# Transformer block, fp32: the output bias moves from TensorE and ScalarE to VectorE

**Profile.** One profiled execution on the slowest core, in us unless ns is written; L12 is line 12 of the kernel. 1 busy time (PEld: TensorE's weight loads), 2 busy tenths in 40 slices (PEclk: granted clock), 3 DMA queues, 4 the chain that ended last, 5 costly groups with the idle time before them and its releaser, 6 DMA issues.

```text
span 942.7 us, 18837 instructions
## 1 busy us (share of the span) xinstructions
PE 875.6 (93%) x6928; PEld 590.2 (63%) x6928; DVE 642.0 (68%) x1304; ACT 525.0 (56%) x909; POOL 320.1 (34%) x534
## 2 busy tenths in 40 slices
PE   3899799998999999999999999999999999998996
PEld 3755254453556676766666676666565656688996
DVE  5667868668787676767776776767768685356653
ACT  2332655655756555655756555655657575744443
POOL 2006523123233333424232332433242333345444
PEclk9877989999999999999999999999999999999999
DMA  3637352343423332232323322222121222121100
GB/s 111 207 104 257 125 197 82 106 133 116 129 84 118 93 108 63 75 120 86 126 74 109 103 84 71 86 64 75 54 85 54 69 70 69 36 64 52 47 13 23
DMA packets 79309, 88.20 MB, mean 94 GB/s; under 512 B 12786, under 2 KB 61555, under 8 KB 79219
## 3 DMA queue, kind: packets, MB, share of 16 engines
q1 hardware_dynamic: 79218, 87.00, 29.2%
HBM read 48.43 MB, written 38.01 MB: 92 GB/s over the span
## 4 chain that ended last, share of the span: by engine, by line
PE 69%; DVE 12%; ACT 9%; issue 5%; POOL 3%; DMA 1%; SPq 1%; POOLq 0%; DVEq 0%; ACTq 0%
PE Rp L597 23%; PE Vp L730 13%; PE Rp L712 10%; PE Rp L674 8%; PE Rp L689 8%; ACT Pt L872 5%; DVE m L1037 5%; PE Rp L699 4%; ACT work L857 1%; DVE st L953 1%; POOL hh_lo L1173 1%; POOL rs L1145 1%; DVE work L965 1%; DVE work L1025 1%; DVE hw L1022 1%
## 5 line engine op out<-in xcount | busy, mean ns | idle before, releaser
L1037 DVE TENSOR_REDUCE m<-Rp 128x2 f32<-128x1024 f32 (+3 forms) x344 | 338.9, 1000 | 95.4 <-PE Rp L689 60.3
L872 ACT ACTIVATE Pt<-Rp 128x1024 f32<-128x1024 f32 (+2 forms) x352 | 292.3, 838 | 101.5 <-PE Rp L712 97.6
L730 PE MATMUL Vp<-Pt,Vg 128*32 128x512 f32 (+3 forms) x1536 | 171.2, 510 | 3.5 <-POOL Pt L1161 2.8
L712 PE MATMUL Rp<-Qs,Ks 50*128 50x512 f32 (+3 forms) x768 | 167.7, 441 | 6.2 <-DVE m L1037 3.4
L689 PE MATMUL Rp<-Ks,Qs 48*128 48x512 f32 (+3 forms) x768 | 148.4, 384 | 25.7 <-DVE m L1037 8.7
L712 PEld LDWEIGHTS Rp<-Qs,Ks 50*128 50x128 f32 x768 | 71.5, 186 | 149.2 <-issue 84.2
L1173 POOL TENSOR_TENSOR hh_lo<-work,hh_hi 128x256 fp32r<-128x256 f32 x128 | 93.6, 741 | 87.5 <-ACT hh_hi L801 87.3
L1022 DVE SCALAR_TENSOR_TENSOR hw<-work,Rp 128x256 f32<-128x256 f32 x128 | 53.8, 420 | 91.2 <-ACT work L842 80.2
L1158 POOL TENSOR_TENSOR spare_p<-spare_p 1x1 f32<-1x1 f32 x128 | 24.1, 188 | 265.4 <-ACT Pt L872 240.3
L597 PE MATMUL Rp<-nT_hi,w_hi 128*128 128x256 f32 x512 | 109.0, 294 | 0.0
L689 PEld LDWEIGHTS Rp<-Ks,Qs 48*128 48x128 f32 x768 | 75.7, 192 | 51.7 <-ACT Pt L872 21.9
(11 more groups left out here) (116 smaller groups left out, 1303.6 us busy)
## 6 DMA issues: line engine op xcount, KB each, us to landing
Qs<-qk_scratch SPq DMA_DIRECT2D x136, 96.0 KB, 2.3
Ks<-qk_scratch SPq DMA_DIRECT2D x136, 96.0 KB, 2.2
o_scratch<-On SPq DMA_DIRECT2D x32, 256.0 KB, 2.9
qk_scratch<-qk_hi SPq DMA_DIRECT2D x28, 256.0 KB, 3.2
qk_scratch<-qk_hi SPq DMA_DIRECT2D x12, 512.0 KB, 2.8
qk_scratch<-qk_lo SPq DMA_DIRECT2D x24, 256.0 KB, 3.2
work<-in_x SPq DMA_DIRECT2D x21, 256.0 KB, 2.9
work<-o_scratch SPq DMA_DIRECT2D x32, 128.0 KB
```

The source lines that it names most:

```text
L712: mm = nc.tensor.matmul(pair("score", 2 * s + p, t)[:, half, at:at + n], Ks[par][lo:lo + 50, pp, kb * P:(kb + 1) * P], Qs[par][lo:lo + 50, ...
L730: mm = nc.tensor.matmul(Vp[32 * h:32 * h + 32, CH - n:CH], Vg[par][:, kb, h, :], Pt[:, s % 2, h, 0:n], start=(kb == 0), stop=(kb == 4 * c ...
L872: nc.scalar.activation(Pt[:, s % 2, 2 * p:2 * p + 2, 0:n], pair("score", 2 * s + p, t)[:, :, 0:n], ACT.Exp, scale=SCALE).then_inc(exp_done, 1)
L1037: nc.vector.tensor_reduce(dst[:, 2 * p:2 * p + 2], pair("max", k, t)[:, :, 0:w], AX.X, ALU.max, negate=True)\
```

**Timings so far.**

- time, median of 3 runs: 945.15 us (945.1 to 950.38)
- profiled execution: its time, its span: 944.83 us, 942.7 us
- TensorE matmul busy: 875.6 us, 93%
- VectorE busy: 642.0 us, 68%
- ScalarE busy: 525.0 us, 56%
- GpSimd busy: 320.1 us, 34%
- chain that ended last, by engine: PE 69%, DVE 12%, ACT 9%, issue 5%, POOL 3%

**Reference program.**

```python
# x: (4, 1024, 256), 16 heads of 16
def attn(x, Wq, Wk, Wv, Wo, bo):
    q, k, v = heads(x @ Wq.T), heads(x @ Wk.T), heads(x @ Wv.T)
    scores = einsum('bhqd,bhkd->bhqk', q, k) / 4.0
    attn = softmax(where(causal, scores, -inf))
    out = einsum('bhqk,bhkd->bhqd', attn, v).transpose(0, 2, 1, 3).reshape(B, S, D)
    return out @ Wo.T + bo                      # bo: (256,)

def ffn(x, W1, W2, W3):
    hidden = fwht(silu(x @ W1.T) * (x @ W3.T))  # Walsh-Hadamard over 1024
    return hidden @ W2.T

x = x + layernorm(attn(layernorm(x), Wq, Wk, Wv, Wo, bo))
x = x + layernorm(ffn(layernorm(x), W1, W2, W3))
```

**Change tried.** The bias is read from memory once into a tile of 128 partitions, each with the whole row. VectorE adds that tile, repeated over the two halves, as it reads the projection out of PSUM and writes `an`. The four bias matmuls of a tile, ScalarE's copy, the bias's two parts and the matrix of ones are gone. What is left of the start-up waits is counted anew.

```diff
-        bo_r = [sb(f"bo_{n}", [P, D], F32R) for n in ("hi", "lo")]
-        ones = sb("ones", [P, P], F32R)
+        bias = sb("bias", [P, D])
...
-                             (bo_row, bo.rearrange("(o n) -> o n", o=1))):
+                             (bias[:], bo.rearrange("(o n) -> o n", o=1).to_broadcast([P, D]))):
...
-                    split_products(half, oT, wo, slice(i * P, (i + 1) * P), slice(0, D), KC, stop=False)
-                    for n in range(2):
-                        mm = nc.tensor.matmul(half, ones[:], bo_r[n][:], start=False, stop=(n == 1))
+                    mm = split_products(half, oT, wo, slice(i * P, (i + 1) * P), slice(0, D), KC)
...
-                elif kind == "attn":
-                    act.wait_ge(c_attn, after(c_attn, c + 1))
-                    act.wait_ge(c_x1, after(c_x1, c))
-                    copy(an, halves).then_inc(c_raw, 1)
...
-            copy(bo_r[0][0:1, :], bo_row).then_inc(hi_set, 1)
...
+                elif kind == "attn":
+                    dve.wait_ge(c_attn, after(c_attn, c + 1))
+                    dve.wait_ge(c_x1, after(c_x1, c))
+                    nc.vector.tensor_tensor(an, halves, bias[:].rearrange("p (o d) -> p o d", o=1).to_broadcast([P, 2, D]), ALU.add)\
+                      .then_inc(c_raw, 1)
...
-            nc.vector.memset(ones[:].bitcast(F32), 1.0)
-            for n in range(2):
-                nc.vector.memset(bo_r[n][:].bitcast(F32), 0.0)
...
-                                (wv[1][:], raw_v, wv[0][:]), (bo_r[1][0:1, :], bo_row, bo_r[0][0:1, :]),
+                                (wv[1][:], raw_v, wv[0][:]),
...
-            split(4)
```

More of the change, by code:

```diff
@@ L292, in block @@
         raw_q, raw_k, raw_v = (raw[:, i * 512:(i + 1) * 512].rearrange("p (k n) -> p k n", k=KC) for i in range(3))
-        hadF, upF, bo_row = On[:, 0, 0:P], On[:, 0, P:2 * P], On[0:1, 1, 0:D]
+        hadF, upF = On[:, 0, 0:P], On[:, 0, P:2 * P]
         raw_wo = raw[:, 1536:2048].rearrange("p (k n) -> p k n", k=KC)
@@ L786, in bodies @@
                     pe.wait_ge(w2_set, 1)
-                    pe.wait_ge(lo_set, 5)
+                    pe.wait_ge(lo_set, 4)
                     pe.wait_ge(w13_set, 3)
```

**Forecast.** TensorE was taken to bound the kernel's middle, with the last four stages running through VectorE, ScalarE and GpSimd. Sum: 945.15 - 5.6 - 0.3 + 0.5 - 1.1 = 938.6 us, range 935.0 to 943.0 us.

**Effect.** The changed kernel took 934.97 us (median of 4 runs, 934.89 to 937.89), and the kernel before 945.37 us (median of 4, 945.1 to 950.38). The profiled execution took 934.89 us, its span 932.9 us.

The account below looks back on a forecast made before the run.

Parts of the forecast that it names:

- the TensorE time of the bias matmuls: Mid-kernel, four bias matmuls per query tile stand in TensorE's chain, 0.47 us; removing them over twelve stages saves 5.6 us.
- VectorE's added work: One add per query tile, 0.69 us, mostly inside VectorE's 1.64 us idle gap before a maximum; charged 0.5 us in all.
- ScalarE's lost copy: A 0.60 us copy per tile, just ahead of an exponential, goes; TensorE hides most, so 0.3 us credited in all.
- a split of the same shape: VectorE's split at 453.77 us in the kernel before, from which the new add was sized at 0.69 us.
- The way to a slower kernel: In-order VectorE delays each following maximum by the whole add, sixteen times 0.69 us: about 947.5 us; slower by over 1%: 0.06.
- the start: Before TensorE's first maxima, ScalarE's bias rounding and VectorE's remainder leave the chain, 0.41 + 0.70 = 1.1 us saved.
- The larger transfer of the spread bias: Loading the bias spread over partitions is a larger transfer, but issued long before it is needed; no cost counted.
- The last four stages: At the kernel's end the chain runs through VectorE, ScalarE and GpSimd, so removing bias matmuls there was counted as nothing.

**Why the prediction was right, where it was right, and where it was not.**

The forecast was 938.6 us, 6.5 us less than before. Measured was 934.97 us, 10.4 us less and 0.03 us below the forecast range of 935.0 to 943.0 us. A second comparison on another chip gave 936.61 against 943.75 us, 7.1 us less.

**The main cause is the TensorE time of the bias matmuls, and it is shown.** The forecast said that four bias matmuls per tile stand in the chain of waits with 0.47 us, and that twelve stages give that back: 5.6 us. In the first two traces stages 4 to 15, measured between ScalarE's copies of the attention output that end stages 3 and 15, went from 602.56 to 596.03 us, 6.53 us less. Taking only these matmuls out of the kernel before gave 596.18 us; putting matmuls of zeros back into only these stages of the changed kernel gave 602.57 us and 6.45 us more in the timed medians. In stage 4 the granted clock differed between executions. Stages 5 to 15 alone took 561.34 to 562.15 us in the five traces with bias matmuls there, and 555.62 to 555.78 us in the three without. The term was 0.9 us too small. Stage 5, for one, became 0.48 us shorter (53.45 to 52.97), while stages 11 to 15, after the last input projections, gained 0.61 to 0.87 us each. In stage 15 a wait of TensorE for GpSimd fell from 1.48 to 1.19 us besides; what gave the rest in the others stays open.

**VectorE's added work and ScalarE's lost copy are together worth nothing, close to the forecast.** The forecast charged 0.5 us for the one and credited 0.3 us for the other. With the copy moved from ScalarE to an add on VectorE and the matmuls kept, the twelve stages took 602.60 us, as before; no run separates the two. In the changed kernel the add took 0.69 us, just the time forecast from a split of the same shape. In the stage that was looked at it fell into VectorE's wait ahead of a maximum, which started 0.06 us after its matmuls ended, and the exponential behind the lost copy then waited 0.78 us for its scores. The way to a slower kernel, sixteen adds of delay, did not happen. The Trainium skill, Perfetto Trace Analysis, section Optimizing Scalar/DVE Operations, says that offloading work to ScalarE may make sense where VectorE is saturated. Here the work went the other way, and the trace agrees: VectorE, at 68% before, was not saturated and had room where this add fell.

**The step that failed: the start was mis-sized.** The forecast took both steps that prepare the bias at the start, ScalarE's rounding and VectorE's remainder, as won: 1.1 us. In the changed trace the chain instead runs through ScalarE's rounding of the output weight and VectorE's remainder of it (0.63 and 0.74 us); the rounding had been hidden behind the bias steps. With only the two bias steps taken out of the kernel before, the steps ahead of the identity matrix, with which TensorE's first maxima are masked, fell from 1.73 to 1.40 us. So 0.33 us is what the chain gave. The larger transfer of the spread bias does not stand in that chain, as forecast.

**The last four stages were counted as nothing, and that holds where the clock is equal.** They were 1.8 us shorter in the first pair of traces. But in the kernel before, the granted clock was 0.50 from 833 to 836 us, and in the changed kernel 1.00 at the same place in its work. A second trace of the kernel before had no fall there and took 109.3 us from the end of stage 15 to the end, against 109.6 us in the changed kernel. Over all eight traces this stretch took 110.85 to 111.76 us in the three with a fall just into stage 16, and 109.05 to 110.43 us in the five without, two of which had the bias matmuls.

**Part of what the forecast missed is the clock of the first pair of traces; the rest is not settled.** The terms that the runs confirm are 6.5 us in the twelve stages and 0.33 us at the start: about 6.9 us. That this is near the forecast is partly luck: the matmuls gave 0.9 us more and the start 0.8 us less than forecast. The second comparison's ratio of 0.993 (0.9912 to 0.9948) means 4.9 to 8.3 us. The first comparison's 0.9898 (0.9876 to 0.992), just beyond the 1% to which the forecast gave a chance of 0.17, means 7.6 to 11.7 us. The two intervals overlap, so no further gain of the change is shown. In the first pair of traces, the 9.8 us between the spans are 6.53 us in the twelve stages, 1.76 us in the last stretch, most of it probably the fall at 833 us, and 1.5 us ahead of stage 4, of which the chain explains 0.33. The other 1.2 us did not come again: in the second traces stage 3 ended at 227.63 us in the kernel before and at 227.86 us in the changed kernel. What stays open is whether the change makes falls of the clock rarer. The fall in stage 16 was in three of the five profiles that have bias matmuls in stages 4 to 15, and in none of the three that do not. TensorE's wait for GpSimd at the end of stage 15 was 1.18 to 1.19 us in those three. In the five it was 1.48, 1.83 and 1.98 us ahead of the three falls, and 1.27 and 2.06 us where none followed. That is too few traces to decide.

**What to carry to other kernels.**

Where the chain of waits lies on TensorE for whole stages, a small matmul that only adds a constant costs at least its distance to the next matmul, as here 0.47 us for four, even when it seems free beside the products it joins. Fold the constant into the pass that empties PSUM, on an engine that waits there. Price what is removed by the chain, and then ask what was hidden just behind it: here the next rounding step took about 0.8 of the 1.1 us expected at the start. Before a difference of a few microseconds is put down to a change, compare the same stages in both traces with the granted clock beside them.

**What the runs showed of the hardware.**

The same kernel lost clock at different places in different executions. In the kernel before it was 0.50 from 833 to 836 us in one trace and from 230.5 to 244 us in another, with spans of 942.7 and 943.0 us. Ahead of the first fall TensorE had waited 1.48 and then 0.28 us at the end of stage 15; in the changed kernel it waited 1.19 and 0.29 us at the same place, and no fall followed. What such a fall costs can be read in the chain of waits of the kernel before, at stage 16:

```profile
831.60 0.94 PE Rp L597 x6
832.54 0.26 PE Rp L652 x2
832.80 1.28 PE Rp L597 x6
834.08 0.43 PE Rp L652 x2
```

Six matmuls of 256 columns take 1.28 us at the 1.2 GHz level, 0.213 us each; in the changed kernel's chain at full clock (2.4 GHz) twelve, from 451.03 us on, take 1.47 us, 0.12 us each. The Trainium skill, TensorE: Matmul & The Clock Gate, section "Wait — 56ns, not 53.3ns?", gives the distance between matmuls issued back to back as columns over 1.2 GHz in the slow state and columns over 2.4 GHz plus about 2.5 ns in the fast one; by it, 256 columns would be an estimated 0.213 and 0.109 us. The slow rows agree; the fast rows show about 0.01 us more.

Over 25 runs on one chip the kernel before spread from 939.47 to 948.32 us, wider than the whole effect of this change. The time went with the mean granted clock: the six fastest runs, up to 941.25 us, had 0.973 to 0.977, and the six slowest, from 946.83 us on, 0.965 to 0.969.
